# A transformer layer on 8 cores: token parts, first quantised blocks and weight loads rearranged on the four late cores

**Profiler page.** One profiled execution on the slowest core, in us unless ns is written; L12 is line 12 of the kernel. 1 busy time (PEld: TensorE's weight loads), 2 busy tenths in 40 slices (PEclk: granted clock), 3 DMA queues, 4 the chain that ended last, 5 costly groups with the idle time before them and its releaser, 6 DMA issues.

```text
span 1703.0 us, 27316 instructions; the slowest of 8 cores (1688.4 to 1703.0 us)
## 1 busy us (share of the span) xinstructions
PE 1640.2 (96%) x8500; PEld 821.3 (48%) x8500; DVE 921.5 (54%) x1241; ACT 989.6 (58%) x1245; POOL 164.5 (10%) x262
## 2 busy tenths in 40 slices
PE   4799999999999999998997899999999999999999
PEld 2454444445445445443453455555555555555554
DVE  3842112788888888887658533333433344444442
ACT  4634445788888888786455677777754333333330
POOL 0001000111111111114543000000000000000000
PEclk9999999999999999999998999999999999999999
DMA  8928997544544545548994788888845565566551
GB/s 198 294 89 230 278 286 275 149 131 135 158 131 140 153 132 141 145 136 154 263 318 167 257 296 297 299 291 313 289 169 192 192 231 199 190 223 239 200 190 66
DMA packets 62484, 350.65 MB, mean 206 GB/s; under 512 B 7552, under 2 KB 12288, under 8 KB 27648
## 3 DMA queue, kind: packets, MB, share of 16 engines
q1 hardware_dynamic: 39168, 284.71, 47.7%
q0 software_dynamic: 13376, 45.62, 14.0%
q10 hardware_dynamic: 9792, 18.49, 3.1%
HBM read 368.18 MB, written 14.68 MB: 225 GB/s over the span
## 4 chain that ended last, share of the span: by engine, by line
PE 88%; DMA 5%; DVE 3%; issue 2%; ACT 1%; SPq 0%; POOL 0%; DVEq 0%; ACTq 0%; POOLq 0%
PE ps L1453 23%; PE ps L1443 21%; PE ps L1271 19%; PE ps L1231 11%; PE ps L1290 4%; PE ps L1306 4%; PE ps L1349 4%; DMA AR<-xg 3%; PE ps L1315 1%; DMA AR<-wvr 1%; DMA AR<-w 1%; DVE AR L706 1%; DMA x2d<-AR 1%; DVE AR L789 0%; DMA AR<-xtr 0%
## 5 line engine op out<-in xcount | busy, mean ns | idle before, releaser
L789 DVE SCALAR_TENSOR_TENSOR AR<-AR,small 128x2048 bf16<-128x2048 f32 (+1 forms) x131 | 300.2, 2303 | 311.7 <-ACT AR L1114 311.6
L1114 ACT ACTIVATE AR<-AR,small 128x2048 bf16<-128x2048 f32 (+1 forms) x131 | 256.5, 1960 | 282.5 <-PE ps L1453 238.6
L1443 PE MATMUL ps<-AR 128*128 128x384 bf16 (+1 forms) x2048 | 395.8, 356 | 12.1 <-DVE AR L789 6.5
L1271 PE MATMUL ps<-AR 128*128 128x512 bf16 (+1 forms) x1536 | 393.6, 370 | 0.9 <-DVE AR L646 0.9
L1453 PE MATMUL ps<-AR 128*128 128x512 bf16 (+1 forms) x2048 | 387.6, 352 | 1.1 <-ACT AR L1173 1.1
L994 ACT ACTIVATE AR<-AR 128x2048 f32<-128x2048 f32 x128 | 244.0, 1906 | 143.9 <-DMA AR<-w 130.1
L1443 PEld LDWEIGHTS ps<-AR 128*128 128x128 bf16 x2048 | 201.3, 99 | 205.7 <-issue 24.0
L1453 PEld LDWEIGHTS ps<-AR 128*128 128x128 bf16 x2048 | 200.4, 98 | 188.3 <-issue 1.5
L1046 ACT ACTIVATE AR<-ps,small 128x512 bf16<-128x512 f32 (+2 forms) x416 | 250.9, 632 | 67.0 <-PE ps L1290 25.6
L706 DVE TENSOR_TENSOR AR<-AR 128x512 f32<-128x512 bf16 (+3 forms) x384 | 228.0, 594 | 57.4 <-ACT AR L1046 35.8
L1231 PE MATMUL ps<-AR 128*128 128x512 bf16 x1024 | 225.8, 382 | 5.2 <-DMA AR<-wvr 5.1
(11 more groups left out here) (83 smaller groups left out, 835.7 us busy)
## 6 DMA issues: line engine op xcount, KB each, us to landing
AR<-w SPq DMA_DIRECT2D x256, 1024.0 KB, 6.8
AR<-wkq POOLq DMA_DIRECT2D x32, 512.0 KB, 8.7
AR<-xg SPq DMA_DIRECT2D x15, 1024.0 KB, 17.6
AR<-wvr POOLq DMA_DIRECT2D x16, 512.0 KB, 12.9
AR<-wor POOLq DMA_DIRECT2D x16, 512.0 KB, 15.9
AR<-x2d ACTq DMA_DIRECT2D x16, 448.0 KB, 10.2
AR<-xtr POOLq DMA_DIRECT2D x16, 256.0 KB, 4.1
x2d<-AR POOLq DMA_DIRECT2D x16, 256.0 KB, 7.2
```

Source lines behind the costliest of these rows:

```text
L789: inst = v.scalar_tensor_tensor(out=buf, in0=stg(n)[:, o:o + buf.shape[1]], scalar=TC[1 if k < 64 else 2], in1=buf, op0=ALU.is_ge, op1=ALU ...
L1114: inst = s.activation(out=buf, in_=stg(n)[:, o:o + buf.shape[1]], func=AF.Sign, scale=SGN_S, bias=TB[1 if k < 64 else 2])
L1271: inst = t.matmul(bank(qc % 2)[:, 0:w], wt[:, dc * 128:(dc + 1) * 128], L.xt(dc)[:, c0:c0 + w], start=(dc == 0), stop=(dc == 15))
L1443: inst = t.matmul(bank(fbank(f))[:, 0:w], wcol(fc, dc), L.x2n(dc, p), start=(dc == 0), stop=(dc == 15))
```

**Timings so far.**

- time, three runs: 1708.77, 1794.59, 1865.15 us
- profiled execution: time, span: 1704.61 us, 1703.0 us
- spans of cores 0 to 3 (early): 1689.5, 1688.4, 1689.3, 1691.6 us
- spans of cores 4 to 7 (late): 1703.0, 1696.3, 1701.8, 1696.4 us
- busy on core 4: PE, DVE, ACT, POOL: 1640.2, 921.5, 989.6, 164.5 us
- PE busy on core 4, 330 to 860 us (attention and output projection of part 0): 520.69 of 530 us
- output weight loads on the page: 16 of 512 KB, 15.9 us from issue to landing
- the same, of core 4 from 770 to 862 us: 14 loads, 18.9 us to landing
- PE on core 4 waits for: quantised block (L789); normalised tokens (L889): 6.5 us; 5.6 us

**Reference program.**

```python
x = x + attn(layernorm(x))      # 4 x 2048 tokens, D 2048, 16 heads of 128, causal
x = x + ffn(layernorm(x))       # D_FF 8192

def ffn(x, w1, b1, w2, b2):
    w1_q = absmean_quant(w1)    # scale = mean|w|; sign(w) where |w| >= 0.7 scale, else 0
    w2_q = absmean_quant(w2)
    h = gelu(x @ w1_q.T + b1)
    return h @ w2_q.T + b2
```

**Patch.** On late cores part 0 has three tiles and part 1 four, so a head has 27 chunks, and the steps between chunks are 3.55 places, not 3.69. The first product takes ten blocks on part 0, then on part 1; eight are quantised during the output projection, five of them in its second half, and buffers for ten are laid out. Output weights 6 to 15 are loaded after the loop with the masks, not in it. The last layernorm's two sums on TensorE come at block 2 and at the start of block 3; before, both lay in block 2. The load of the fifth staged tile waits for a V weight no longer; the sixth and seventh do. The early cores keep their program.

```diff
--- before.py
+++ after.py
@@ -34,13 +34,13 @@
     EARLY = False
     TILES = [15 - i for i in range(16)]
     NQ = 7
-    PARTS = [(0, 4), (4, 7)]
+    PARTS = [(0, 3), (3, 7)]
     RING = [2, 3, 4, 7]
     AVB = [5, 6]
     NP = 6
     PS = 512
     KG = [(0, 512), (512, 512), (1024, 512), (1536, 512)]
-    OFF, STEP = 31, 3.69
+    OFF, STEP = 31, 3.55
     SQ_D, BND_D, MAX_D, EXP_D, MASK_D, ADD_D, HL_D, DEN_D, AO_D = 6, 17, 3, 1, 3, 8, 13, 20, 10
     BQ, RT, BO = 21, 24, 27
     T1H, T1A, T1S, T1B = 13, 20, 41, 92
@@ -49,15 +49,17 @@
     SUM_REL = [[8, 40, 68], [8, 40, 68]]
     SUM_HALF = False
     CQ = {3: ["w"], 5: ["w"], 7: ["w"], 8: ["s"], 9: ["s"], 10: ["s"], 11: ["s"], 12: ["s"], 13: ["s"], 14: ["s"],
-          16: ["s"], 18: ["s"], 20: ["s"], 22: ["s"], 24: ["s"], 27: ["w"], 28: ["w"], 29: ["w"]}
-    QV = {5: 1, 7: 1, 9: 1}
-    QL, QM, QE = 1, 1, {1: 1, 3: 1, 5: 1}
+          16: ["s"], 18: ["w"], 20: ["w"], 21: ["s"], 22: ["s"], 23: ["s"], 24: ["w"], 25: ["s"], 26: ["w"],
+          28: ["w"]}
+    QV = {5: 1, 7: 1, 9: 1, 20: 1, 22: 1, 26: 1, 28: 1, 30: 1}
+    QL, QM, QE = 1, 0, {4: 1}
+    F1S = 2
     SUM_D = 2.75
     XB = [5, 3, 4, 6, 0, 1, 2]
     S1, S2 = 1, 3
-    FIRST = [(fc, 0) for fc in range(8)] + [(fc, 1) for fc in range(8)]
-    STRETCH = 8
-    DW = {6: 0, 7: 3}
+    FIRST = [(fc, p) for p in range(2) for fc in range(10)]
+    STRETCH = 10
+    DW = {8: 0, 9: 4}
 
 
 class Early:
@@ -84,6 +86,7 @@
           38: ["s"], 40: ["s"], 42: ["s"]}
     QV = {16: 1, 17: 1, 18: 1, 31: 1, 35: 1, 36: 1}
     QL, QM, QE = 0, 0, {}
+    F1S = 4
     SUM_D = 3.1
     XB = [3, 4, 5, 0, 1, 2]
     S1, S2 = 2, 5
@@ -262,7 +265,7 @@
 
     lastp = C.NPT - 1
     if not C.EARLY:
-        return (k - 8 if k < 13 else k - 5, lastp)
+        return (k - 10 if k < 15 else k - 5, lastp)
     if k < 30:
         return (k - 6, lastp)
     if k < 32:
@@ -320,36 +323,39 @@
...
         def wq(k):
 
-            if 5 <= k < 8:
+            if 5 <= k < 10:
                 s = 4 * (k - 5) + 1
                 return [(b16(r2 + (s + 2 * q) * 1024, 1024), 1024 * q) for q in range(2)]
-            return [(b16(ring[k % 5 if k < 5 else (k - 8) % 5], 2048), 0)]
+            return [(b16(ring[k % 5], 2048), 0)]
...
@@ -517,8 +523,8 @@
                             q.wait_ge(sem["qf"], pi + 1)
                     if n == 0:
                         continue
-                    if n in (4, 5):
-                        q.wait_ge(sem["wv02" if n == 4 else "wv03"], 16)
+                    if n in (5, 6):
+                        q.wait_ge(sem["wv02" if n == 5 else "wv03"], 16)
                     src = xg[i] if kind == "x" else w12[i]
                     q.dma_start(out=stg(n), in_=src).then_inc(sem[f"st{C.STS[n]}"], 16)
                 q.wait_ge(sem["ys0"], 8 * NPT * 16)
@@ -583,7 +589,7 @@
                         if j == 11:
                             gp.wait_ge(sem["qmm"], 6 * H)
                         wo_load(j)
-                    if not C.EARLY and PER * H + 2 <= m < PER * H + 2 + 7 * 14 and (m - PER * H - 2) % 7 == 0:
+                    if not C.EARLY and PER * H + 2 <= m < PER * H + 2 + 7 * 4 and (m - PER * H - 2) % 7 == 0:
                         j = 2 + (m - PER * H - 2) // 7
                         if j == 2:
                             gp.wait_ge(sem["qmm"], 6 * H)
@@ -598,6 +604,8 @@
                         resid0(nr)
                         nr += 1
                 if not C.EARLY:
+                    for j in range(6, 16):
+                        wo_load(j)
                     for j in range(nr, 16):
                         resid0(j)
                 for n in range(NC):
@@ -1094,7 +1102,7 @@
                             s.wait_ge(sem["f1m"], NF)
                         if k >= 70:
                             s.wait_ge(sem["f2m"], k - 69)
-                    elif k < 8:
+                    elif k < 10:
                         if k >= 5:
                             s.wait_ge(sem["nrm"], k - 4)
                         elif k >= 3:
@@ -1165,7 +1173,7 @@
                             ns += 1
 
                 for f, (fc, p) in enumerate(C.FORD):
-                    if f == 2:
+                    if f == C.F1S + 1:
                         ln2_rstd(NPT - 1)
                     s.wait_ge(sem["f1m"], f + 1)
                     if C.EARLY and (fc, p) in ((5, 1), (6, 0)):
@@ -1421,7 +1429,7 @@
                 lp = NPT - 1
                 for f, (fc, p) in enumerate(C.FORD):
                     w = W[p]
-                    if f == 2:
+                    if f == C.F1S:
                         t.wait_ge(sem["lnv"], 3 * lp)
                         ln2_sum(lp, L.acc1, "a1", 15 * NPT)
                     if f == C.T2A + 4:
@@ -1435,7 +1443,7 @@
                     else:
                         t.wait_ge(sem["gel"], f - 6)
                     for dc in range(16):
-                        if f == 2 and dc == 10:
+                        if f == C.F1S + 1 and dc == 0:
                             t.wait_ge(sem["lnv"], 3 * lp + 1)
                             ln2_sum(lp, L.acc2, "a2", 15 * NPT)
                         if fc == 0 and dc % 2 == 0:
```

More of the change, by code:

```diff
@@ L322, in __init__ @@
         self.wob = lambda j: b16(z1 + j * 2048 if j < 2 else r1 + (j - 2) * 2048, 2048)
-        self.rsb = lambda n: f32(z3 + 768 * (n % 3), 384)
-        self.sq2 = lambda n: f32(z3 + 2304 + (n % 2) * 1024, 512)
+        self.rsb = lambda n: f32(z3 + 1024 * (n % 3), 512)
+        self.sq2 = lambda n: f32(z3 + 3072 + (n % 2) * 1024, 512)
         def x2s(j, p):
             if p == 0:
-                return f32(r2 + j * 2048 + 1024, 512)
-            return f32(z3 + 4352 + j * 768 if j < 2 else r1 + (j - 2) * 1024, 384)
+                return f32(r2 + j * 2048 + 1024, 384)
+            return f32(z3 + 5120 + j * 1024 if j < 2 else r1 + (j - 2) * 1024, 512)
         self.x2s = x2s
@@ L333, in __init__, with x2npair @@
         self.mean = f32(r1 + 30720, 512)
-        self.rstd = lambda p: f32(z3 + 5888 if p == 0 else r1 + 28672, 512)
+        self.rstd = lambda p: f32(z2 + 6144 if p == 0 else r1 + 28672, 512)
         def x2pair(e, p):
             if p == 0:
[L338 to L341, removed]
+                return f32(r2 + e * 4096, 2048).rearrange("p (c s) -> p c s", s=1024)[:, :, 512:896]
+            o = z3 + 5120 if e == 0 else r1 + (e - 1) * 2048
+            return f32(o, 1024).rearrange("p (c s) -> p c s", s=512)
         self.x2pair = x2pair
-        self.x2n = lambda dc, p: b16((z2 if p == 0 else z3) + dc * Late.W[p], Late.W[p])
-        self.x2npair = lambda e, p: b16((z2 if p == 0 else z3) + 2 * e * Late.W[p], 2 * Late.W[p]).rearrange(
-            "p (c s) -> p c s", s=Late.W[p])
+        def x2npair(e, p):
+            w = Late.W[p]
+            o = z2 + 768 * e if p == 0 else (z3 + 1024 * e if e < 7 else r1 + 31744)
+            return b16(o, 2 * w).rearrange("p (c s) -> p c s", s=w)
+        self.x2npair = x2npair
+        self.x2n = lambda dc, p: x2npair(dc // 2, p)[:, dc % 2, :]
         def wq(k):
-            if 5 <= k < 8:
+            if 5 <= k < 10:
                 s = 4 * (k - 5) + 1
                 return [(b16(r2 + (s + 2 * q) * 1024, 1024), 1024 * q) for q in range(2)]
-            return [(b16(ring[k % 5 if k < 5 else (k - 8) % 5], 2048), 0)]
+            return [(b16(ring[k % 5], 2048), 0)]
         ring = [z1 + 4096, z1 + 6144, z3 + 7168, z1, z1 + 2048]
```

**Effect.** Run time went up by 2.5%.

The changed kernel takes 1754.08 us against 1711.97 us, a ratio of 1.0251 (95% interval 1.0233 to 1.0269): 42 us slower.

What follows compares the result with a forecast made beforehand. TensorE was taken to bound nearly all. Of 19 us lost, 10 stay (8 stall, 1 extra chunk, 1 residue), so 9 come off core 4: 1694 us; with about 2 above the span and a few more, 1700 us, range 1689 to 1716.

Steps and rivals of the forecast that it cites:

- the overlap: Output projection, late cores: ten late output weight loads run beside it; the sum holds no cost for them.
- the chain: Late output weight loads in busy queues, GpSimd's stores behind them, projection starved: 30 us, 1725 us; no chance of its own.
- its own rival: The starved output projection with a fallen clock: 30 us, 1725 us; no own chance, slower by over 2% got 0.03.
- the extra chunk of each head: Attention on late cores: one more chunk a head under the new part split, counted at 1 us.
- The third step: Turn from output projection to first product, late cores: some 19 us lost to idle time and low clock fall to 10.
- The new stall of 8 us: First product, late cores: normalising of part 1 ends 8 to 10 us after the ten part 0 blocks; 8 us counted.

**Why the prediction was wrong.**

The prediction was 1700 us, some 10 us faster; the changed kernel took 1754.08 us against 1711.97. The loss of 42 us has two main causes of like size, both on the late cores: output weight loads that were issued in one batch and held up the output projection (17 to 21 us), and a K buffer in attention that is read too late for its next writer (16 to 18 us). With both undone and all else of the change kept, the time was 1717.54 us, so together they are 36.5 us of the 42.

The first cause is the output weight loads behind the last masks. Put back into the mask loop, alone, they brought the changed kernel from 1754 to 1733 us; moved behind the masks in the kernel before, alone, they made it 17 us slower. Ten loads of 512 KB stood in one row on GpSimd's DMA queue. The first store of the residual stream landed only behind them, and GpSimd stood 29.7 us for it, with ScalarE behind it for 28.8 us. TensorE then paid at a layernorm sum, where it waited 11.2 us for GpSimd's addition, and with a granted clock of 0.80 from 880 to 900 us.

The sum of the prediction puts this at nothing: the step that failed is the overlap, that ten loads in a row pass beside the projection at no cost. The prediction did name the chain, with the stores behind the loads, as its strongest way to a slower time, at 30 us and 1725 us. But its range ended at 1716 us, so it left its own rival out, and the chance of 0.03 for a time slower by over 2% (1746 us) does not cover it, for 1725 us is less than 1% slower. The range was the wrong part: the profile before already had output weights landing at 18.9 us each, and no row spoke against the chain. The way of the loss was half right. TensorE was hardly short of weights (4.8 us in 4 waits for them in the changed kernel); the stores behind them did it. The cost was 17 to 21 us, less than the 30 that were named.

The second cause was not seen. The prediction put the new split of the parts, in attention, at 1 us for the extra chunk of each head. With the four key groups projected in reverse order, and nothing else touched, the changed kernel went from 1754.1 to 1736.3 us, and a head from 32.75 back to 31.74 us (31.71 in the kernel before). The part boundary moved from tile 4, which is also a boundary of the key groups, to tile 3, which is inside group 0 (keys 0 to 3). So group 0 is read by the last but one chunk of a head, 5 places after the place where VectorE wants to overwrite it two heads on. On core 5 VectorE stood 29.4 us in 13 heads for such scores, before 10.8; on core 7 TensorE stood 11.4 us in 15 waits for the maximum that comes behind the overwriting. The term failed because it counted added work, which is indeed free (27 chunks in 31.74 us a head), and not who reads a buffer last.

The third step, that 19 us of thin running after the projection would fall to 10, was right in its kind and wrong in its sum. With the two causes undone, the waits for quantised blocks and normalised tokens fell from 11.0 to 4.3 us on core 7, as was expected. The new stall of 8 us, at the normalising of part 1, did not come: its pairs of wide operations took 1.22 + 1.22 us where the sum had 1.21 + 2.02, and behind the sums TensorE never waited for them. (The prediction's own numbers, a start 6 to 10 us into the blocks and 26 us of each, give an end 6 to 10 us behind them, not 8 to 10; that changes little.) In place of that stall came a larger one ahead of it. The prediction had the last layernorm sums 6 to 10 us into the first product. They came 23 us after the projection's end, for TensorE waited 13.3 us for the last residual addition on VectorE. So the kernel with both causes undone is 5.5 us slower than before by its ratio of 1.0032 (3 to 8 us; 7.5 us by the medians), where 9 us of gain stood in the sum.

What made that addition late is known in part. Taking three of the five compares of VectorE out of the second half of the projection halved the wait, to 6.4 us, but raised the one for quantised blocks from 2.0 to 14.6 us, and the time rose to 1722.53 us. The traces show the other part: VectorE stood 21.5 us for residual loads, before 6.7, the longest time for one that ScalarE had issued some 11 us late, behind sums of absolute weights. The prediction has no term for these loads. No run changed them alone, so this part is read from the traces and its size stays open.

That the early cores stay where they are and bound any gain at some 11 us was right: 1688.5 us for the slowest of them after, 1691.6 before.

On VectorE's order: the Trainium skill says in "Perfetto Trace Analysis", section "Tensor Engine Instruction (MATMUL, LD_WEIGHTS)", that ScalarE, VectorE and GpSimd take their instructions strictly in order. The trace agrees: in the changed kernel the maximum on VectorE started at 466.18 us, right behind an eviction that had stood 2.32 us, though the two share no data and the matmul that the maximum reads had ended at 463.06 us.

**What to carry to other kernels.**

When a tile boundary moves, list for every reused buffer the last reader and the next writer in schedule order, before and after. Here a slack of -5 places could be worked out from the constants, and it cost more than all added instructions.

Look at what a queue carries behind a batch of loads. Here the weights themselves came in time, and a small store behind them, for which an engine waited, landed 34.9 us after its issue. Ask for which later transfer someone waits, not only when the loads are needed.

When a wait for one thing is cut by giving an engine more work earlier, ask which sum or store that engine owes in the same stretch, and also what it waits for there itself: VectorE owed the last additions, and for 21.5 us it was idle for loads that another engine issued late.

**What the runs showed of the hardware.**

On core 7 of the changed kernel, a store of 192 KB on GpSimd's queue took 8.2 us in the median. Two loads of 192 KB that followed ten loads of 512 KB converting from f32 to bf16 took 37.6 us (median of the ten 21.5 us; of 14 such loads on this core before, 16.2). Meanwhile the 16 DMA engines were fully busy (share 1.02) at 222 GB/s from 840 to 860 us. They were as full (0.99) at 311 GB/s from 880 to 900 us, when the ten were through and mostly plain loads ran. A full DMA share does not by itself say how many bytes move.
